# Five buffers for the rows of x and y, later row loads, and earlier copies of w_o in an eight-core attention kernel

**Profile.** One profiled execution on the slowest core, in us unless ns is written; L12 is line 12 of the kernel. 1 busy time (PEld: TensorE's weight loads), 2 busy tenths in 40 slices (PEclk: granted clock), 3 DMA queues, 4 the chain that ended last, 5 costly groups with the idle time before them and its releaser, 6 DMA issues.

```text
span 2371.4 us, 45879 instructions; the slowest of 8 cores (2342.6 to 2371.4 us)
## 1 busy us (share of the span) xinstructions
PE 2295.7 (97%) x15242; PEld 1222.5 (52%) x15242; DVE 1359.0 (57%) x2729; ACT 698.4 (29%) x1241; POOL 890.8 (38%) x864
## 2 busy tenths in 40 slices
PE   5999999989999999999899999999999999999998
PEld 2445555434459555544347845554444955554443
DVE  5225777646563477755555367665557347676443
ACT  3135555324300344412220044432220034442000
POOL 0100000111138877511116877721113887751110
PEclk9999999999999999999999999999999999999999
DMA  8999676787748999868884577776895668876442
GB/s 204 197 219 206 145 167 166 181 223 200 181 100 131 142 147 144 145 177 223 200 186 82 95 113 114 110 159 213 221 204 113 104 97 112 113 146 149 151 155 72
DMA packets 268564, 368.05 MB, mean 155 GB/s; under 512 B 169520, under 2 KB 169520, under 8 KB 260144
## 3 DMA queue, kind: packets, MB, share of 16 engines
q0 software_dynamic: 77632, 209.75, 45.2%
q1 hardware_dynamic: 171264, 121.67, 22.8%
q10 hardware_dynamic: 19440, 33.69, 6.2%
HBM read 402.78 MB, written 50.33 MB: 191 GB/s over the span
## 4 chain that ended last, share of the span: by engine, by line
PE 83%; DMA 10%; DVE 3%; issue 2%; ACT 2%; DVEq 0%; ACTq 0%; POOL 0%; POOLq 0%; SPq 0%
PE pj L1427 34%; PE pj L1497 25%; PE pj L1490 9%; PE pj L1444 9%; DMA y<-xys 5%; DMA xys<-x 3%; DVE bst L978 1%; ACT xys L774 1%; PE px L1576 1%; DMA ring<-w_v 1%; PE pa L1558 1%; PE po L1595 1%; PE po L1592 1%; PE pj L1622 1%; DMA stg<-w_f 1%
## 5 line engine op out<-in xcount | busy, mean ns | idle before, releaser
L1427 PE MATMUL pj<-ring,big 128*128 128x512 bf16 x4992 | 1101.7, 382 | 29.7 <-DVE tf L1281 17.3
L1427 PEld LDWEIGHTS pj<-ring,big 128*128 128x128 f16 (+1 forms) x4992 | 488.2, 98 | 620.7 <-issue 54.4
L1497 PE MATMUL pj<-big,ring 128*128 128x512 f16 x2688 | 609.0, 379 | 11.1 <-ACT xys L774 4.9
L1497 PEld LDWEIGHTS pj<-big,ring 128*128 128x128 bf16 x2688 | 253.0, 98 | 296.3 <-issue 20.4
L688 POOL DMA_DIRECT2D y<-xys x128 | 73.3, 574 | 431.9 <-DVE xys L1303 418.9
L1444 PE MATMUL pj<-big,ring 128*128 128x512 f16 x1024 | 230.8, 379 | 0.0
L1490 PEld LDWEIGHTS pj<-ring,big 128*128 128x128 f16 x4032 | 225.6, 98 | 1.4
L1490 PE MATMUL pj<-ring,big 128*128 128x128 bf16 x4032 | 226.1, 219 | 0.0
L774 ACT COPY xys<-pj 128x512 f32<-128x512 f32 x144 | 84.1, 584 | 445.7 <-PE pj L1497 445.7
L1281 DVE SCALAR_TENSOR_TENSOR tf<-pj,r,c_b 128x512 f32<-128x512 f32 x128 | 94.8, 747 | 158.1 <-PE pj L1427 133.9
L1121 DVE SCALAR_TENSOR_TENSOR xys<-pj,lnr,xys 128x512 f32<-128x512 f32 x144 | 107.7, 748 | 134.3 <-ACT xys L774 111.3
(11 more groups left out here) (122 smaller groups left out, 2215.9 us busy)
## 6 DMA issues: line engine op xcount, KB each, us to landing
ring<-w_qk POOLq DMA_DIRECT2D x192, 256.0 KB, 7.3
stg<-w_f SPq DMA_DIRECT2D x32, 1024.0 KB, 9.3
ring<-wscf POOLq DMA_DIRECT2D x64, 512.0 KB, 8.4
xys<-x ACTq DMA_DIRECT2D x128, 256.0 KB, 5.5
y<-xys POOLq DMA_DIRECT2D x128, 256.0 KB, 5.6
xln<-x SPq DMA_DIRECT2D x28, 1024.0 KB, 10.0
ring<-wsco POOLq DMA_DIRECT2D x48, 512.0 KB, 6.8
ring<-w_vq POOLq DMA_DIRECT2D x72, 256.0 KB, 7.7
```

Source lines behind the costliest of these rows:

```text
L1427: last = tensor.matmul(bank[:, :], src(k, m), ring[c % 3][:, k * 512:(k + 1) * 512], start=(k == 0), stop=(k == NT - 1))
L1497: last = tensor.matmul(bank[:, :], weights(k), tokens(k, 0, 512), start=(k == 0 and fresh), stop=(k == 7), skip_group_check=add_on)
```

**Timings so far.**

| what | before |
|---|---|
| time, median of 3 runs | 2394.66 us (2392.21 to 2576.98) |
| profiled execution, its own time | 2373.15 us |
| span of its slowest core (core 5) | 2371.4 us, clock 0.992 |
| spans of all cores | 2342.6 to 2371.4 us, clock 0.992 to 0.998 |
| PE, DVE, ACT, POOL busy | 97%, 57%, 29%, 38% |
| chain that ended last: y<-xys and xys<-x | 5% and 3% |
| VectorE idle ahead of the last add of o (L1303), for x rows | 65.2 us |
| landing of y<-xys and of xys<-x, median | 5.6 and 5.5 us |
| the six quads of v in phase 1 | about 705 to 782 us of the span |

**Task.**

```python
x  = L0_attn_x                              # (8, 4096, 2048) float32, one of 8 per core
xn = _layernorm(x)
q, k, v = (xn @ W + b for Wq, Wk, Wv)       # 16 heads of 128
qf, kf  = elu(q) + 1, elu(k) + 1
# causal linear attention in chunks of 128:
out = (inter + intra) / (z_inter + z_intra + 1e-6)
s   = out @ Wo + bo                         # "o"
Wt  = clip(round(W / mean(|W|)), -1, 1)     # ternary weights of f
g   = silu(_layernorm(xn) @ Wt)             # "f"
return x + s * g                            # "y"
```

**Patch.** The buffers `xy` become five; the fifth takes the place of the second of the two sum buffers `to`. The loads beside f are for rows 0 to 4, at f tiles 2 to 6 (before: rows 0 to 3 at tiles 0 to 3); those beside o are for rows 5 to 7 at o tiles 2 to 4 (before: rows 4 to 7 at tiles 2 to 5). Row k waits for the store of row k - 5 (before: k - 4). With one sum buffer, an o eviction waits for the last add of the tile before it. Of the sixteen copies of w_o twelve are started two at a time in the six quads of v and the last four in quads 8 to 11 (before: one in each of quads 0 to 15).

```diff
@@ -77,6 +77,14 @@
 
 X_AT = [{x_step(p, m): (p + 1) * MT + m for m in range(MT)} if p + 1 < NP else {}
         for p in range(NP)]
+
+
+NXY = 5
+
+
+def stores(b, n):
+
+    return (n - b + NXY - 1) // NXY
 
 
 def of_fo(i):
@@ -310,7 +318,8 @@
             er = [sb(f"er{i}", [128, 512], F32, cx) for i in range(2)]
         with ExitStack() as cx:
             tf = [sb(f"tf{i}", [128, 512], F32, cx) for i in range(2)]
-            to = [sb(f"to{i}", [128, 512], F32, cx) for i in range(2)]
+            to = sb("to", [128, 512], F32, cx)
+            xy4 = sb("xy4", [128, 512], F32, cx)
 
             with ExitStack() as cy:
                 qh = [sb(f"qh{i}", [128, T], BF16, cy) for i in range(2)]
@@ -346,7 +355,7 @@
         ptr = [t.ap().bitcast(F16) for t in px + [pa, po]]
         xbig = [t.ap().bitcast(F16) for t in big]
         sg = [sgs[:, i * 512:(i + 1) * 512] for i in range(8)]
-        xy = [xys[:, i * 512:(i + 1) * 512] for i in range(4)]
+        xy = [xys[:, i * 512:(i + 1) * 512] for i in range(4)] + [xy4[:, :]]
         eps_ln, minus1 = consts[:, 0:1], consts[:, 1:2]
         b1 = [lnr[:, 0:NT], lnr[:, NT:2 * NT]]
 
@@ -359,8 +368,8 @@
         s_w = [[sem(f"w{i}_{j}") for j in range(4)] for i in range(3)]
         s_x = [sem(f"x{i}") for i in range(4)]
         s_xt = [sem(f"xt{i}") for i in range(2)]
-        s_xr = [sem(f"xr{i}") for i in range(4)]
-        s_ys = [sem(f"ys{i}") for i in range(4)]
+        s_xr = [sem(f"xr{i}") for i in range(NXY)]
+        s_ys = [sem(f"ys{i}") for i in range(NXY)]
         s_br = [sem(f"br{i}") for i in range(2)]
         s_ot = [sem(f"ot{i}") for i in range(4)]
         s_ktd = [sem(f"ktd{i}") for i in range(4)]
@@ -687,7 +696,7 @@
                 gpsimd.wait_ge(s_yd, k + 1)
                 gpsimd.dma_start(
                     out=y_out[g * 128:(g + 1) * 128, n * 512:(n + 1) * 512],
-                    in_=xy[k % 4]).then_inc(s_ys[k % 4], 16)
+                    in_=xy[k % NXY]).then_inc(s_ys[k % NXY], 16)
 
             load_chunk(0)
             gpsimd.wait_ge(s_xn, 5)
@@ -703,8 +712,11 @@
                                 if a + 1 < NQA:
                                     weight_sums(p, a + 1)
                                 load_chunk(c0 + NCV + a + 3)
-                                if p == 1 and a < 16:
-                                    narrow_o(a)
+                                if p == 1 and a < NVQ:
+                                    narrow_o(2 * a)
+                                    narrow_o(2 * a + 1)
+                                elif p == 1 and NVQ + 2 <= a < NVQ + 6:
+                                    narrow_o(a + 4)
                         continue
                     if i < FO0 or p == 0:
                         c = c0 + (i + 1) // 8 + 2
@@ -720,8 +732,8 @@
                         if o:
                             store_y((k // NG * 4 + n) * 8 + m)
             store_y(NP * 32 - 1)
-            for i in range(4):
-                gpsimd.wait_ge(s_ys[i], 16 * (NP * 32 // 4))
+            for i in range(NXY):
+                gpsimd.wait_ge(s_ys[i], 16 * stores(i, NP * 32))
 
         @block.scalar
         def _(scalar):
@@ -783,6 +795,7 @@
                     scalar.wait_ge(s_mm, mm_product(p, NVQ + qd, P4))
                     if qd == 0:
                         scalar.wait_ge(s_yd, p * 32)
+                        scalar.wait_ge(s_ys[4], 16 * stores(4, p * 32))
                         scalar.wait_ge(s_b1, 1)
                     else:
                         scalar.wait_ge(s_kq, p * 64 + (qd - 1) * 4 + 3)
@@ -884,14 +897,14 @@
 
             def load_xr(p, n, m):
                 k = (p * 4 + n) * 8 + m
-                if k >= 4:
-                    scalar.wait_ge(s_ys[k % 4], 16 * (k // 4))
-                if p > 0 and n == 0 and m == 0:
+                if k >= NXY:
+                    scalar.wait_ge(s_ys[k % NXY], 16 * (k // NXY))
+                if n == 0 and m == 0:
                     scalar.wait_ge(s_kq, (p + 1) * 64)
                 g = p * MT + m
-                scalar.dma_start(out=xy[k % 4],
+                scalar.dma_start(out=xy[k % NXY],
                                in_=x_in[g * 128:(g + 1) * 128, n * 512:(n + 1) * 512]
-                               ).then_inc(s_xr[k % 4], 16)
+                               ).then_inc(s_xr[k % NXY], 16)
 
             def copy_x(m):
 
@@ -951,10 +964,10 @@
                     if i - 3 in LN_AT[p] and p == 0:
                         copy_x(LN_AT[p][i - 3])
                     if i >= FO0:
-                        if not o and m < 4:
-                            load_xr(p, n, m)
-                        if o and 2 <= m < 6:
-                            load_xr(p, n, m + 2)
+                        if not o and 2 <= m < 7:
+                            load_xr(p, n, m - 2)
+                        if o and 2 <= m < 5:
+                            load_xr(p, n, m + 3)
 
         @block.vector
         def _(vector):
@@ -1024,7 +1037,7 @@
 
                 slot = (P1, P6, P7)[k]
                 if a == 0:
-                    vector.wait_ge(s_ys[k], 16 * 8 * p)
+                    vector.wait_ge(s_ys[k], 16 * stores(k, p * 32))
                 else:
                     vector.wait_ge(s_vev, p * 32 + NVG + (a - 1) * 4 + (1, 4, 2)[k])
                 vector.wait_ge(s_mm, mm_product(p, a, slot))
@@ -1290,17 +1303,17 @@
                 vector.wait_ge(s_mm, mm_group(p, i))
                 if m == 0:
                     vector.wait_ge(s_br[k % 2], 16 * (k // 2 + 1))
-                if j >= 2:
-                    vector.wait_ge(s_yd, j - 1)
-                vector.tensor_tensor(to[j % 2][:, :],
+                if j >= 1:
+                    vector.wait_ge(s_yd, j)
+                vector.tensor_tensor(to[:, :],
                                      bank_of("g", p, i)[:, :],
                                      brow[k % 2][:, :], ALU.add).then_inc(s_oev, 1)
                 vector.wait_ge(s_oev, j + 1)
                 vector.wait_ge(s_silu, j + 1)
-                chained(vector.tensor_tensor(to[j % 2][:, :], to[j % 2][:, :],
+                chained(vector.tensor_tensor(to[:, :], to[:, :],
                                              sg[m], ALU.mult))
-                vector.wait_ge(s_xr[j % 4], 16 * (j // 4 + 1))
-                vector.tensor_tensor(xy[j % 4], to[j % 2][:, :], xy[j % 4],
+                vector.wait_ge(s_xr[j % NXY], 16 * (j // NXY + 1))
+                vector.tensor_tensor(xy[j % NXY], to[:, :], xy[j % NXY],
                                      ALU.add).then_inc(s_yd, 1)
 
             vector.memset(eps_ln, EPS_LN)
```

**Forecast.** The prediction took the program as bound by TensorE, busy 97% of the span, with only waits and clock to win. It summed 2394.7 - 14 - 4 + 3 = 2379.7, about 2380 us, between 2358 and 2402.

**Outcome.** Run time went up by 2.0%.

The changed kernel takes 2435.98 us (median of 4 runs, 2421.2 to 2500.39) against 2393.43 us (4 runs of the kernel before, 2384.05 to 2576.98). It takes 1.0197 times the kernel before, 95% interval 1.0141 to 1.0253. The longest run of each kernel fell in a state in which one die's clock is low; the two medians take it in, while the ratio and all that follows leave such runs, and the cores of such a die, out. The profiled execution took 2423.68 us; its slowest core (core 6) spanned 2422.1 us at a mean clock of 0.985.

A forecast was written before the change was run, and what follows sets the result against it.

The forecast's parts named there:

- the copies at 3 us lost: Beside v: two copies for each product instead of about one, 3 us taken off the gain.
- the rows at 14 + 4 us gained: Beside f and o: 14 us of TensorE's 17.3 + 3.2 us eviction waits, and 4 us of clock gained.
- the backlog of two copies for each quad: Beside v: it should mostly fit in the one product by which the loads run ahead, costing only 3 us.
- The warning: Beside v: DMA engines already showed shares of 0.89 and 0.97 with about one copy for each product.
- The prediction's own way to the other side: Copies saturate the weights' queue: share 1.24, v's 77 us 18 us longer; with rows held up, 2413 us; no separate chance.
- The first half of this step: Beside f: loads wait for stores seven tiles old instead of four, taking away most of the 17.3 us.
- beside o nothing is lost: Beside o: loads win only one tile; one sum buffer costs VectorE a little, off the path.
- a gain of one tile: Beside o: what the row loads were said to win, at 3.45 us a tile.

**Why the prediction was wrong.**

The kernel became slower, 1.0197 times the time before (interval 1.0141 to 1.0253). Both halves of the change cost about one per cent: the earlier copies alone 1.0088 (1.0036 to 1.0141), the row buffers and later loads alone 1.0107 (1.0041 to 1.0173). The forecast of 2380 us had put the copies at 3 us lost and the rows at 14 + 4 us gained. The copies made weights land late, and TensorE's idle time in v, q and k of phase 1 rose from 6.3 to 17.6 us; the rows of x came late for o, and TensorE's waits for the eviction of o rose from 3.2 to 45.2 us on the slowest core. In both halves transfers that start at another time met transfers that TensorE's work hangs on.

**The copies beside v.** The step that failed is the one that let the backlog of two copies for each quad (the prediction says product) fit into the lead by which the weights are loaded, at 3 us. Moved alone, the copies cost about 21 us. They landed after 20.8 us on that run's slowest core, where the kernel before had 12.7 on its own; the weights behind them came late, GpSimd stood still for 22 us (18.7 for w_qk, 3.2 for w_vq; before, 0.0) ahead of the weight sums, and TensorE idled for the 17.6 us (mean of the cores). The warning was there: shares of 0.89 and 0.97 with one copy for each quad. The prediction's own way to the other side, that the copies stretch v by 18 us, came near in size, though the share beside v reached 1.01 and 1.03 on that core and not 1.24, and nearly half of the added idle time lay behind v, in q and k. It was put aside for a lead that had not been measured. That it is bytes and not GpSimd's time shows in a run with as many copy instructions for each quad but the bytes of the kernel before: idle time 6.8 us, GpSimd's waits for weights 0.3 us.

**The row buffers and loads.** The first half of this step was right in the main: the loads wait for older stores, and TensorE's wait for f fell from 17.3 to 1.4 us on the slowest core. (The 17.3 us were those of one core; as a mean of eight the wait fell from 6.6 to 2.2.) What failed is the conclusion that 14 us and 4 us of clock are then won, and that beside o nothing is lost. In the changed kernel TensorE's waits moved from f to o (3.2 to 45.2 us on the slowest core), and the mean clock of the slowest core went from 0.992 to 0.985. With the copies put back as they were, the row buffers and later loads took 1.0107 times the time before. Two things make this loss: an order of starts, seen beside the last column block n = 3, and the lateness of the loads, seen beside n = 1. In the changed kernel TensorE's idle time rose about equally by both as a mean of the cores (phases 1 and 2 together: n = 3 from 3.9 to 9.5 us, n = 1 from 0.0 to 6.5), but the slowest core, which sets the time, lost 36 us beside n = 3 and 4 beside n = 1.

**The order of starts** is what the prediction did not look at. Eight DMA transposes bring the next phase's normalised x. The sixth had mostly gone out 0.4 us behind the loads of that phase's w_v, in 11 of 16 cases (8 cores, 2 phases); in the changed kernel it went out up to 1.4 us ahead of them in 9 of 16. In 4 of these 9, and in none of the other cases, transposes, weights, rows and stores then piled up: the seventh transpose took 40 to 49 us (21 at most before), rows of x up to 30 us on the slowest core, and TensorE idled 14 to 20 us beside n = 3 each time.

That this order is needed for the pile-up was shown by putting it back. With five buffers and the loads at the first f tiles the kernel took 1.0131 times the time before and idled 20.9 us beside n = 3 of phases 1 and 2; with one wait more, which holds the sixth transpose and the load of x ahead of it until the last o tile of n = 2 is done, it took 0.9974 (interval 0.9945 to 1.0004) and idled 0.0 us there. So the fifth buffer and the single sum buffer cost nothing of their own that shows, and without the pile-up and with early loads the kernel is level with the one before or a little faster.

The Trainium skill, "DMA: Bandwidth & Descriptors", section "Issuing engines are not separate DMA queues", says that transfers from ScalarE, SyncE and GpSimd all end on the same 16 DMA engines and interleave. The traces agree in the pile-up: in the same 80 us of phase 1, ScalarE's rows of x, GpSimd's stores of y and SyncE's transposes landed late together, after 19.9, 25.9 and 37.7 us (medians, loads early), and after 5.9, 5.5 and 8.1 with the order put back. Beside v they hardly show it: with the copies moved alone SyncE's transposes of k (ktok<-sgs) landed after 12.2 us (mean of the cores' medians, 705 to 900 us), and after 11.4 in the kernel before.

**The lateness of the loads** is the other part. With the loads at f tiles 2 to 6 and the same added wait of the sixth transpose, the idle time beside n = 3 was all but gone (0.4 us; one of 16 seventh transposes still took 33 us) but 10.7 us stayed beside n = 1, against 2.0 with early loads and 0.0 before. What this costs in time is not shown: two comparable runs, 2367.79 and 2389.70 us, give no interval. The row of o tile 5 waits for the store of o tile 0; on one core of the changed kernel that store took 17.0 us and the load 14.5, more than the 17.3 us of the five tiles between them. The prediction counted this as a gain of one tile and set no landing times against it; the median landings of the whole run before, 5.6 and 5.5 us, would have fitted, and those beside n = 1 after the change did not.

**What stays open.** The early order alone is not enough: in the kernel before and with the copies moved alone, the sixth transpose also went out up to 1.4 us early in 15 of 32 cases, and the seventh took 18 us at most in those. With five buffers it did not always pile up either. What goes with it is that the sixth transpose itself is slow: in the 11 pile-ups of the run with early loads 8 to 24 us of it were still to come when the seventh went out, in the kernel before 5 us at most. What in the traffic of five rows tips it was not isolated, nor why the sixth goes out early, nor why the store of the first o tile of n = 1 takes 17 us; that the second transpose of the phase went out just before it and took 20 to 31 us (10 to 16 before) is a hint and no proof. The wait was not tried on the kernel before, so what five buffers gain beyond it is not known. In the changed kernel the idle time in v, q and k of phase 1 is 25.6 us against 17.6 with the copies alone. Most of the difference is TensorE's wait for the DMA transposes of k (8.9 against 3.1 us, mean of the cores); it lies mainly on two cores, and such waits of 14 to 25 us came on single cores of other runs with five buffers too. No run was made to tell the reason.

**What to carry to other kernels.**

A wait that is taken away can also let go of whatever stood behind it in the same engine's order. Look at which transfers that engine releases next, and with what they will then meet, before counting the wait as won. Transfers added to a stretch whose queue is already full can cost about their own bytes in time (here about 21 us, where the prediction's estimate from the DMA share came to 18), and the lead of a ring is worth only as much as its landing times show. Size a buffer's slack by landings in the busy stretch (15 to 17 us here), not by the median of the run (5.6 us).

**What the runs showed of the hardware.**

With five buffers and early loads, a shift of about 1.4 us in the start of one DMA transpose (and the load of x with it) against four weight loads decided whether the next transpose took 8 to 18 us in all 16 cases or 32 to 53 in 11 of 16. In the pile-up the DMA share was higher while less was moved: 1.13 at 132 GB/s without the wait, 0.77 at 157 GB/s with it, in 80 us from the same point of the program. Here a high share with falling GB/s was the mark of it; a share of 1.15 at 155 GB/s, in the kernel before, went with almost full TensorE work.

TensorE's granted clock, whose two levels are 1.2 and 2.4 GHz, fell after gaps in its work: to a mean of 0.86 in the window with 40.12 us of work out of 60 and 0.93 in that with 63.86 of 80, while it stayed at 1.00 in the two windows without a gap (60.00 of 60 and 80.00 of 80). The fall came behind the gaps: the window with 34.12 of 40 us still had 1.00, and the three after it 0.96. So the loss is larger than the gaps alone.
